# A start-up in four parts, squares on another engine, and a matmul loop written out

### Which function is being tuned?

```python
x = _layernorm(x)                                   # 4096 x 128
feat_1, feat_2 = x @ a[:128], x @ a[128:]
e = leaky_relu(feat_1 + feat_2.T, 0.2)
U = softmax(where(adj > 0, e, NEG_INF), axis=1)     # 4096 x 4096
P = 0.5 * U
rowsum = sum(U * P, axis=1)                         # the sums of squares
prop_u = U @ x                                      # first propagation
...
pu = U @ feat                                       # second propagation
```

### What was edited?

The norms are computed for each of the four loads of x, and in each part VectorE and ScalarE normalise one group of four tiles; ScalarE makes all the copies of turned columns, and TensorE puts the products with `a` between the transposes. The column sum is taken by group. ScalarE runs one Exp on a constant early. The squares go from GpSimd to VectorE, and GpSimd makes its quarter of `v` first. In superblock 0 ScalarE makes two high parts of an even pair and three of an odd one, VectorE the third of the even pairs. The fourth and fifth load of the adjacency matrix are issued ahead of the store of the thresholds. TensorE's loop over superblocks 2 to 5 becomes straight code.

```diff
--- before.py
+++ after.py
@@ -120,6 +120,7 @@
         stats = pro[:, 1280:1472].rearrange("p (t c) -> p t c", c=6)
         diag = pro[:, 1792:1920]
         colsum = pro[:, 1600:1601]
+        colparts = pro[:, 1608:1616]
         quarter = pro[:, 1664:1792]
         meanvar = pro[:, 1536:1600].rearrange("p (t c) -> p t c", c=2)
@@ -226,7 +227,7 @@
         adj_in = [sem(f"adj_in{n}") for n in range(SLOTS)]
         ln_done, sq_done = sem("ln_done"), sem("sq_done")
         norm_done = [sem("norm_dve"), sem("norm_act")]
-        x_turned, copied = sem("x_turned"), [sem("copied_dve"), sem("copied_act")]
+        x_turned, copied, affine_ready = sem("x_turned"), sem("copied"), sem("affine_ready")
         hi_done = sem("hi_done")
         temp_in, temp_exp, f_done, f1_ready = sem("temp_in"), sem("temp_exp"), sem("f_done"), sem("f1_ready")
         f1_turned, f1_copied = sem("f1_turned"), sem("f1_copied")
...
@@ -367,6 +366,9 @@
             for m in range(SLOTS):
                 load(m)
+            for m in range(2):
+                sp.wait_ge(gt_done, m + 1)
+                load(m + SLOTS)
             sp.wait_ge(f1_copied, 1)
             sp.dma_start(thr_dram, thrT).then_inc(thr_out, 16)
@@ -375,7 +377,7 @@
             sp.sem_inc(feat_out, 16)
             for m in range(ALL):
                 s, c = m // CHUNKS, m % CHUNKS
-                if m + SLOTS < ALL:
+                if 2 <= m < ALL - SLOTS:
                     sp.wait_ge(gt_done, m + 1)
                     load(m + SLOTS)
                 if c == 2 and s < S - 1:
@@ -468,27 +470,6 @@
                                            bass.bass_isa.ReduceOp.max).then_inc(max_done, 1)
             pool.wait_ge(parts_ready, 1)
-            sqv = sq[:].rearrange("p t g (k c) -> p g t k c", k=2)
-            nc.gpsimd.tensor_tensor(pf[:, 17:19], pf[:, 15:17], pf[:, 15:17], ALU.mult)
-            nc.gpsimd.tensor_scalar(pf[:, 19:21], pf[:, 13:15], QS, None, ALU.mult)
-            pool.drain()
-            nc.gpsimd.tensor_tensor(pf[:, 17:19], pf[:, 17:19], pf[:, 19:21], ALU.mult)
-            pool.drain()
-            for c in range(3):
-                for k, src in enumerate((pf[:, 15:17], pf[:, 17:19])):
-                    nc.gpsimd.tensor_copy(sqv[:, :, :, k, c], src)
-                pool.drain()
-                if c < 2:
-                    for k, src in enumerate((pf[:, 15:17], pf[:, 17:19])):
-                        nc.gpsimd.tensor_tensor(src, src, sqv[:, :, :, k, c], ALU.subtract)
-                    pool.drain()
-            pool.drain().then_inc(squares_ready, 1)
-
-            nc.gpsimd.tensor_copy(wts[:, :, 0], pf[:, 10])
-            nc.gpsimd.tensor_copy(wts[:, :, 2], pf[:, 11])
-            nc.gpsimd.tensor_tensor(wts[:, :, 1], pf[:, 10], pf[:, 10], ALU.mult)
-            nc.gpsimd.tensor_tensor(wts[:, :, 3], pf[:, 11], pf[:, 11], ALU.mult)
-
             for t in range(1, T, 2):
                 hi, lo = v[:, 1, t, 0:F], v[:, 1, t, F:2 * F]
                 nc.gpsimd.tensor_scalar(hi, xn[:, t], mant[:, 1, t:t + 1], None, ALU.mult)
@@ -496,6 +477,12 @@
                 pool.drain()
                 nc.gpsimd.tensor_tensor(lo, quarter, hi, ALU.subtract)
                 pool.drain().then_inc(quarter_done, 1)
+
+            nc.gpsimd.tensor_copy(wts[:, :, 0], pf[:, 10])
+            nc.gpsimd.tensor_copy(wts[:, :, 2], pf[:, 11])
+            nc.gpsimd.tensor_tensor(wts[:, :, 1], pf[:, 10], pf[:, 10], ALU.mult)
+            nc.gpsimd.tensor_tensor(wts[:, :, 3], pf[:, 11], pf[:, 11], ALU.mult)
+            pool.drain()
             def softmax_sums(s):
                 sl = ds(s * SB, SB)
@@ -636,18 +623,26 @@
         def _(act):
             act.wait_ge(temp_in, 16)
             nc.scalar.activation(coe[:, 5:10], coe[:, 0:5], ACT.Exp, scale=-1.0).then_inc(temp_exp, 1)
-            act.wait_ge(ln_done, 1)
-            nc.scalar.activation(rstd[:], meanvar[:, :, 1], ACT.Sqrt).then_inc(sq_done, 1)
-
-            act.wait_ge(ln_done, 2)
-            for g in range(1, NG, 2):
-                for t in range(g * SB, (g + 1) * SB):
+            def copy_columns(g):
+                act.wait_ge(x_turned, g + 1)
+                nc.scalar.activation(xnt[:, g * W:(g + 1) * W], bank[g % 7][:], ACT.Copy).then_inc(copied, 1)
+
+            for k in range(XG):
+                sl = slice(k * T // XG, (k + 1) * T // XG)
+                act.wait_ge(ln_done, k + 1)
+                nc.scalar.activation(rstd[:, sl], meanvar[:, sl, 1], ACT.Sqrt).then_inc(sq_done, 1)
+                act.wait_ge(affine_ready, k + 1)
+                for t in range((2 * k + 1) * SB, (2 * k + 2) * SB):
                     ins = nc.scalar.activation(xn[:, t], xn[:, t], ACT.Identity, scale=rstd[:, t:t + 1],
                                                bias=nbias[:, t:t + 1])
                 ins.then_inc(norm_done[1], 1)
-            for g in range(1, NG, 2):
-                act.wait_ge(x_turned, g + 1)
-                nc.scalar.activation(xnt[:, g * W:(g + 1) * W], bank[g % 7][:], ACT.Copy).then_inc(copied[1], 1)
+                if k:
+                    copy_columns(2 * k - 2)
+                    copy_columns(2 * k - 1)
+            copy_columns(NG - 2)
+            copy_columns(NG - 1)
+            act.wait_ge(const_done, 1)
+            nc.scalar.activation(small[:, 0, 0:1], meancol[:], ACT.Exp)
             def edge_signs(m):
@@ -706,7 +701,7 @@
                     if p % CP == 0 and m + 2 < ALL:
                         edge_signs(m + 2)
                     if s == 0:
-                        high_parts(xn, 2 * p, QUARTERS[0:3])
+                        high_parts(xn, 2 * p, QUARTERS[0:2 + p % 2])
                     positive_masks(s, 2 * p, s * PAIRS + p, p)
                     if s > 1 and p == 1:
                         act.wait_ge(feat_ready, s - 1)
@@ -849,33 +844,34 @@
             nc.vector.tensor_tensor(coe[:, 11:12], coe[:, 6:7], coe[:, 5:6], ALU.mult)
             nc.vector.tensor_scalar(coe[:, 8:9], coe[:, 3:4], -1.0, None, ALU.mult)
-            for t in range(T):
-                if t % (T // XG) == 0:
-                    dve.wait_ge(x_in[t * XG // T], 16)
-                nc.vector.bn_stats(stats[:, t], xn[:, t])
-            dve.drain()
-            for t in range(T):
-                nc.vector.bn_aggr(meanvar[:, t], stats[:, t])
-            dve.drain()
-            nc.vector.tensor_scalar(meanvar[:, :, 1], meanvar[:, :, 1], EPS, None, ALU.add).then_inc(ln_done, 1)
-            nc.vector.tensor_copy(mean[:], meanvar[:, :, 0])
-            dve.wait_ge(sq_done, 1)
-            nc.vector.reciprocal(rstd[:], rstd[:])
-            dve.drain()
-            nc.vector.scalar_tensor_tensor(nbias, mean[:], -1.0, rstd[:], ALU.mult, ALU.mult)
-            dve.drain().then_inc(ln_done, 1)
-            for g in range(0, NG, 2):
-                for t in range(g * SB, (g + 1) * SB):
+            for k in range(XG):
+                ts = range(k * T // XG, (k + 1) * T // XG)
+                sl = slice(ts[0], ts[-1] + 1)
+                dve.wait_ge(x_in[k], 16)
+                for t in ts:
+                    nc.vector.bn_stats(stats[:, t], xn[:, t])
+                dve.drain()
+                for t in ts:
+                    nc.vector.bn_aggr(meanvar[:, t], stats[:, t])
+                dve.drain()
+                nc.vector.tensor_scalar(meanvar[:, sl, 1], meanvar[:, sl, 1], EPS, None, ALU.add).then_inc(ln_done, 1)
+                nc.vector.tensor_copy(mean[:, sl], meanvar[:, sl, 0])
+                dve.wait_ge(sq_done, k + 1)
+                nc.vector.reciprocal(rstd[:, sl], rstd[:, sl])
+                dve.drain()
+                nc.vector.scalar_tensor_tensor(nbias[:, sl], mean[:, sl], -1.0, rstd[:, sl], ALU.mult, ALU.mult)
+                dve.drain().then_inc(affine_ready, 1)
+                for t in range(2 * k * SB, (2 * k + 1) * SB):
                     ins = nc.vector.tensor_scalar(xn[:, t], xn[:, t], mean[:, t:t + 1], rstd[:, t:t + 1],
                                                   ALU.subtract, ALU.mult)
                 ins.then_inc(norm_done[0], 1)
-            for g in range(0, NG, 2):
-                dve.wait_ge(x_turned, g + 1)
-                nc.vector.tensor_copy(xnt[:, g * W:(g + 1) * W], bank[g % 7][:]).then_inc(copied[0], 1)
-
-            dve.wait_ge(copied[1], NG // 2)
+
+            for g in range(NG):
+                dve.wait_ge(copied, g + 1)
+                nc.vector.tensor_reduce(colparts[:, g:g + 1], xnt[:, g * W:(g + 1) * W], X, ALU.add)
+            dve.wait_ge(const_done, 1)
             dve.drain()
-            nc.vector.tensor_reduce(colsum, xnt, X, ALU.add)
+            nc.vector.tensor_reduce(colsum, colparts, X, ALU.add)
             dve.drain()
             nc.vector.tensor_scalar(diag, ident[:], colsum, None, ALU.mult).then_inc(diag_ready, 1)
@@ -914,6 +910,22 @@
             dve.wait_ge(colmean_done, 1)
             nc.vector.tensor_copy(colmean[:], bank[7][:, P:P + F]).then_inc(colmean_in, 1)
```

(51 more changed lines are left out.)

### Where does the old version spend its time?

One profiled execution on the slowest core, in us unless ns is written; L12 is line 12 of the kernel. 1 busy time (PEld: TensorE's weight loads), 2 busy tenths in 40 slices (PEclk: granted clock), 3 DMA queues, 4 the chain that ended last, 5 costly groups with the idle time before them and its releaser, 6 DMA issues.

```text
span 828.2 us, 31568 instructions
## 1 busy us (share of the span) xinstructions
PE 742.4 (90%) x12471; PEld 705.4 (85%) x12471; DVE 645.5 (78%) x2024; ACT 634.5 (77%) x1114; POOL 244.3 (30%) x392
## 2 busy tenths in 40 slices
PE   1838899999789999999998897999989998898897
PEld 1837799999789999999998897999889998787676
DVE  6568999999968999998869988655777658554455
ACT  3549989999969999998666776777777877664443
POOL 2078321312120404133310513050474206701700
PEclk9659999999989999999999999999999999999899
DMA  8064577878848788895396414473156622873101
GB/s 254 14 218 154 158 228 218 258 250 240 258 143 261 238 242 246 244 278 154 97 376 218 131 45 133 121 195 101 40 166 177 183 66 69 236 205 110 50 16 38
DMA packets 118035, 141.45 MB, mean 171 GB/s; under 512 B 8280, under 2 KB 74880, under 8 KB 117888
## 3 DMA queue, kind: packets, MB, share of 16 engines
q1 hardware_dynamic: 102272, 120.69, 47.6%
q0 software_dynamic: 5680, 14.19, 5.9%
q10 hardware_dynamic: 9936, 4.53, 1.9%
HBM read 112.81 MB, written 26.56 MB: 168 GB/s over the span
## 4 chain that ended last, share of the span: by engine, by line
PE 60%; DVE 12%; issue 8%; ACT 7%; POOLq 4%; POOL 3%; DVEq 3%; DMA 2%; SPq 0%; ACTq 0%
PE bank L1523 38%; PE bank L1646 4%; DVE ring L960 3%; PE bank L1693 3%; PE bank L1678 3%; ACT ring L666 3%; PE bank L1634 3%; PE bank L1543 2%; PE bank L1649 2%; POOLq L496 1%; PE bank L1507 1%; POOL edges L495 1%; DMA nat<-feat_dram 1%; ACT hT L657 1%; POOLq L498 1%
## 5 line engine op out<-in xcount | busy, mean ns | idle before, releaser
L1523 PE MATMUL bank<-v,ring 128*128 128x128 f16 x8192 | 544.6, 220 | 46.2 <-DVE ring L960 17.9
L1523 PEld LDWEIGHTS bank<-v,ring 128*128 128x128 bf16 x8192 | 490.0, 98 | 55.3 <-issue 26.7
L666 ACT ACTIVATE ring<-edges,kpow 128x512 bf16<-128x512 int8 x512 | 350.5, 717 | 113.3 <-PE bank L1523 85.0
L960 DVE TENSOR_SCALAR ring<-edges,kpow 128x512 bf16<-128x512 int8 x512 | 237.1, 495 | 72.5 <-PE bank L1523 50.5
L1529 PE MATMUL bank<-sq,ring 128*128 128x6 bf16 x2048 | 285.2, 168 | 0.0
L1529 PEld LDWEIGHTS bank<-sq,ring 128*128 128x128 bf16 x2048 | 197.2, 96 | 2.2 <-issue 2.2
L941 DVE TENSOR_SCALAR z<-thr,f 128x512 uint8<-128x512 f32 x256 | 114.8, 491 | 1.0
L593 POOL DMA_INDIRECT z_dram<-edges,wts x48 | 50.4, 1049 | 173.2 <-DVE wts L1254 150.4
L547 POOL TENSOR_SCALAR t<-xs,mant 128x128 f16<-128x128 f32 x24 | 21.3, 899 | 166.2 <-DVE xs L993 166.2
L950 DVE SCALAR_TENSOR_TENSOR edges<-bank,z 128x256 uint32<-128x256 uint32 x128 | 54.1, 422 | 7.6 <-DVE z L941 0.5
L604 POOL DMA_INDIRECT edges<-y_dram,edges x48 | 52.4, 1091 | 24.8 <-issue 24.8
(11 more groups left out here) (273 smaller groups left out, 828.5 us busy)
## 6 DMA issues: line engine op xcount, KB each, us to landing
stage<-in_adj SPq DMA_DIRECT2D x43, 1024.0 KB, 5.7
nat<-in_adj SPq DMA_DIRECT2D x21, 1024.0 KB, 5.6
edges<-w_dram SPq DMA_DIRECT2D x69, 256.0 KB
z_dram<-scr SPq DMA_DIRECT2D x18, 512.0 KB, 7.5
edges<-z_dram SPq DMA_DIRECT2D x69, 64.0 KB
y_dram<-edges ACTq DMA_DIRECT2D x69, 64.0 KB, 2.7
v<-v_dram SPq DMA_DIRECT2D x12, 256.0 KB, 4.1
edges<-in_x SPq DMA_DIRECT2D x4, 512.0 KB, 6.7
```

The costliest lines, as they stand in the source:

```text
L666: nc.scalar.activation(by_tile(ring[:, 0, (2 * p + q) % 4, :]), by_pair(codes8[:, ds((jt + q) * N + s * W, W)]), ACT.Relu, scale=kpow[:, 0 ...
L960: nc.vector.tensor_scalar(by_tile(ring[:, 1, (2 * p + q) % 4, :]), by_pair(codes8[:, ds((jt + q) * N + s * W, W)]), float(NEG), kpow[:, 2, ...
L1523: mm = nc.tensor.matmul(acc[t][:, g * F:(g + 1) * F], lhs, v[:, g, jt + q, k * F:(k + 1) * F], start=lead and g + k == 0 and t % 2 == 0, s ...
```

### How long did it take before?

| what | value |
|---|---|
| time, median of 3 runs | 829.13 us (826.97 to 834.29) |
| profiled execution: its time, its span | 829.97 us, 828.2 us |
| TensorE matmul busy | 742.4 us, 90% of the span |
| VectorE busy, ScalarE busy | 645.5 us (78%), 634.5 us (77%) |
| GpSimd busy | 244.3 us (30%) |
| 80 to 90 us: PE, VectorE, ScalarE, GpSimd busy | 7.58, 9.69, 9.98, 8.57 us of 10 |
| 90 to 100 us: PE, VectorE, ScalarE busy | 8.27, 9.69, 9.93 us of 10 |
| 110 to 130 us: PE, VectorE, ScalarE busy | 20.00, 18.82, 19.05 us of 20 |
| 210 to 240 us: PE busy, mean granted clock | 22.51 us of 30, 0.89 |
| first matmul of the first propagation | starts at 54.77 us |

### What was expected?

The prediction took the late start, superblock 0 (ScalarE, then VectorE) and TensorE's halt at the loop's turn as the bounds. 10 us plus 6.5 us, about 16.5 us, gave 829.1 to 812.5 us, range 804 to 821 us.

### Did it help?

Run time went down by 0.93%.

The changed kernel took 822.16 us (median of 9 runs, 821.06 to 826.0) against 830.28 us before (median of 9 runs, 826.97 to 834.52): a ratio of 0.9907, with a 95% interval of 0.9883 to 0.9932. It is about 8 us faster. The forecast was 812.5 us, between 804 and 821 us.

A forecast was written before the change was run, and what follows sets the result against it.

The forecast's parts named there:

- 10 us from the start and superblock 0: Start through superblock 0: of the 14 us at the first matmul about 10 remain, superblock 1 near 90 instead of 99.91 us.
- 6.5 us from the loop: TensorE at the loop's turn: of 7.5 us standing still without a releaser, about 6.5 us should go in straight code.
- the forecast's worry that straight code would halt in more places: TensorE's straight code: instruction fetch halts it too; with superblock 0 no faster, about 830 us; within 1% had chance 0.06.
- The factors six us earlier: Start: with products between the transposes, VectorE's statistics and norms end near 25 us and factors come about 6 us earlier.
- The first masks near 41 us: Start of propagation: without squares ahead, GpSimd's first quarter comes near 40 us and the first masks near 41 us.
- Superblock 0 limited by VectorE at 6.2 us for two pairs: Superblock 0: VectorE becomes the limit near 6.2 us per two pairs; eight rounds from near 39 us reach about 90 us.

### Why the forecast missed

The main cause of the measured 8 us is that TensorE's hardware loop over superblocks 2 to 5 became straight code; the rest of the change, taken together, costs time. Written out alone in the kernel before, the loop took the time from 830.7 to 818.8 us, 11.9 us; put back into the changed kernel, it took the time from 822.2 to 834.0 us, 11.8 us. The changed kernel with the loop put back is 3.3 us slower than the kernel before (834.0 against 830.7 us, ratio 1.0041, interval 1.0005 to 1.0077). The forecast had it the other way round: 10 us from the start and superblock 0, 6.5 us from the loop.

**The loop: right in its mechanism, too small in size.** The forecast took 6.5 of the 7.5 us for which TensorE stood still from 200 to 235 us. It looked at that stretch alone. From 120 to 380 us TensorE stood for 9.9 us without a releaser in five places before, and for 0.7 us in one after, which has its like before (between 280 and 295 us after, between 295 and 310 us before). And after the halt of 6.2 us the engine came back at the lower level, 1.2 GHz: granted clock 0.50 from 230 to 234 us, 47 matmuls in 4 us against 84 of the changed kernel. Halts and slow stretch make 11 us between the first evacuations of superblocks 0 and 7. What fills the halt is not shown; it is gone in straight code, and the forecast's worry that straight code would halt in more places did not come true.

**The factors six us earlier: they came 1.6 us earlier.** The forecast held that with the products with `a` between the transposes only the last group's would remain behind the last copies, and that VectorE's four rounds of statistics and norms would set the end, near 25 us. VectorE's rounds did end at 24 us, but they were not the limit. TensorE was. Once its first products had begun at 15.8 us it had no pause until 34 us, 2.45 us for four transposes and eight passes. The forecast had not added up TensorE's own work. A pass also took longer than in the block of before: the weight loads lasted 334 ns, against 192 ns behind 32 unbroken transposes (in the kernel with only the loop written out), and 333 ns where the granted clock read 0.50 in the kernel before. By its duration that is the lower level, although the granted clock reads 1.00 in the changed kernel. With the four-part norms kept and the products in one block, the loads still took 333 ns and the products came 5.5 us later still; so the mixed order helps, and the level has to do with the transposes that now come in small parts. That last link is argued, not shown. Nor is the 1.6 us a firm gain: with the old start, in the kernel with only the loop written out, the products were there at 32.50 us, earlier than in any kernel with the new start. The Trainium skill says in "TensorE: Matmul & The Clock Gate", section "What's actually happening", that the throttled state is the default and activity lifts it. The trace agrees in so far as the unbroken 32 transposes of before speed up, from 224 ns a load at first to 172 ns between 22 and 24 us. In the changed kernel TensorE had no pause from 15.8 to 34 us and its loads stayed at 333 ns; why is not shown.

**The first masks near 41 us: the failed step.** The forecast followed the factors to GpSimd's first quarter of `v` and put the masks right behind it. It left out the second way: the masks also need the thresholds (VectorE compares with them to make the codes), which go to DRAM and come back. Even before, VectorE's copy of them came only at 43.35 us, and the change put two loads of 1 MB ahead of their 16 KB store. The store took 7.5 us instead of 1.4 us, the copy came at 49.82 us, and the masks at 51.9 us. With only those two loads moved back behind the thresholds the kernel took 816.2 us instead of 822.2 us, and the first evacuation of superblock 0 came 5.4 us earlier. The forecast gave the early loads no term at all. GpSimd's first quarter, which it put near 40 us, was late as well: begun only at 44.41 us, and at 42.43 us with the loads moved back.

**Superblock 0 limited by VectorE at 6.2 us for two pairs: right at its end only.** The forecast had eight rounds of two pairs at 6.2 us each, from a start near 39 us to the end of superblock 0. The last two took 6.15 and 6.16 us, but the five before them 6.0 to 7.2 us. Before the change a round took 6.1 to 6.4 us from pair 4 (counted from 0) on, so from there the changed kernel lost 1.6 us (38.6 against 37.0 us for six rounds), and 2.4 us with the two loads moved back (39.4 us). VectorE now makes one high part more in two pairs, about 0.3 us, and while GpSimd was still making its parts VectorE's own instructions were longer: the one that compares the thresholds took 554 ns from 70 to 80 us, and 480 ns from 92 to 99 us, after GpSimd had stopped at 84.0 us. The forecast's 6.2 us holds once GpSimd is done. That GpSimd's work is what lengthens them fits the times, but no run shows it alone.

The gain lies ahead of that. From the thresholds to pair 4 the kernel before took 19.6 us and the changed one 12.7 us. Most of it is the wait for GpSimd's quarter of `v`, which the squares had held up: TensorE's first matmul came 11.4 us after the thresholds before (54.77 us) and 5.4 us after them now (55.19 us), and with the two loads moved back it came at 48.76 us. Gain and loss together shorten the way from the thresholds to the first evacuation from about 73 us to 68.0 to 69.8 us, in six kernels with the new start: some 4 us, but counted from the thresholds, not from the factors. The share of each part of the change in it was not run alone. VectorE took 51 us from the copy of the thresholds to superblock 1, as many as the forecast had from 39 to 90 us, in part by luck, as its rounds were longer and its first one shorter. So nearly all of the miss there, 101.08 us instead of 90 us, lies in the start.

**The sum.** Loop 11.8 us instead of 6.5 us. Start and superblock 0: -3.3 us instead of +10 us, of which the two early loads account for 6.0 us. Without them the rest is worth 2.6 us: 816.2 us, against 818.8 us of the kernel before with only the loop written out. The ranges of those two, 814.9 to 818.8 us and 816.4 to 821.0 us, overlap, so this gain is not shown to be more than nothing. The difference between the forecast's 10 us and these 2.6 us is above all that the thresholds came no earlier than before, 43.19 against 43.35 us, although the products were ready 1.4 us sooner, at 34.32 us; with only the loop written out, the old start had them at 39.80 us. ScalarE, which copies the thresholds for their store, was now still on its edge signs until about 37 us, while before it had been done with them by 29 us. With the thresholds put ahead of those edge signs the kernel took 815.9 us, no measurable gain: VectorE was then busy with the squares until 42.1 us.

### What carries over to other kernels?

A stage with several inputs starts with the last one: before a gain at one input is counted, follow each of the others back to its own start, transfers of a few KB included. A large load that is issued "early" ahead of a small transfer on the path can cost more than it prefetches: here 2 MB ahead of 16 KB cost 6 us. A hardware loop on the engine that bounds the kernel can halt, here for 1.0 us near its entry and 6.2 us at its turn; look at every wait without a releaser over the whole loop, and add the slow stretch behind a long halt. Work that is moved onto a nearly full engine lengthens the stage: take its pace over the whole stage, and not only from the stretch where it is fastest.

### What was not expected of the hardware?

- Halts of TensorE's loop: 6.2 us at the turn (6.3 us with the loop put back), 0.3 to 1.3 us at other places, against one of 0.7 us in the changed kernel, two of 0.3 and 0.7 us with only the loop written out, and 4 us at the granted clock of 0.50 behind the long one.
- The granted clock read 1.00 in the whole start of the changed kernel, while the same weight load took 334 ns, as at 0.50 before, and 192 ns at its best. The first f16 matmuls of the propagation agree: they took 291 ns on average in both kernels, where the reading is 0.50 before and 1.00 after, and 217 ns later on. The Trainium skill warns in "TensorE: Matmul & The Clock Gate", section "Seeing it yourself", that such clock records have been observed to be unreliable. These loads and matmuls agree with it: here the duration tells the level, and not the reading.
- In the kernel before, the granted clock fell from 1.00 to 0.50 between 24 and 28 us while TensorE was busy without a pause, with passes of two columns. How soon it fell differed between executions of the same code: 11.56 us for the block in one, 8.65 us in another.
- A small store landed after 1.4 us with no loads ahead, 4.5 us from another queue beside 2 MB of loads (one run), and 7.5 us behind them in the same queue (6.9 us with the loop put back).
- GpSimd's first instruction on the factors came late in every kernel: 43.80 us before, 42.43 us with the loads behind the thresholds, 44.41 us with them ahead, though the factors are ready near 38 to 39.5 us. What it waits for the profile doesn't show.
